# Attention score tiles in a ring of three PSUM banks, with the turned maxima in the ring and one bank for the V products

## What was changed

The two score banks become three (0, 1 and 7). Every score tile and every turned block of maxima takes the next place (slot) of one ring through these banks, and one semaphore, `slot_used`, counts what ACT has read out of the ring. The turned maxima are copied out by ACT and no longer by DVE. The V products of both query halves use bank 6 alone, so the first V product of a half waits until ACT has copied the half before it out. In the units that begin a half (`v % BT == 0`) both parts of the V product stand together, behind the third score tile and the second chunk. ACT copies the V result out ahead of the unit's first exponential, no longer in the middle of the unit. GpSimd's masking and the store of the turned maxima wait on the new semaphore.

```diff
+
+
+SLOTS = GH * UNITS + HALF
+S_BANKS = (0, 1, 7)
+
+
+def slot_of(u, head, ahead=True):
+
+    return 1 + GH * u + head + (u > LAG) + (u > BT + LAG and ahead)
+
+
+def turn_slot(g, qh):
+
+    if qh:
+        return GH * (LAG + 1) + 1
+    return 0 if isinstance(g, int) and g == 0 else GH * (BT + LAG + 1) + 2 - SLOTS
 
 
...
-                sp.wait_ge(mT_copied, n + 1)
+                sp.wait_ge(slot_used, SLOTS * (GROUPS * a + g) + turn_slot(g, qh) + 1)
...
             def turn_max(a, g, qh):
                 n = HALF * (GROUPS * a + g) + qh
                 pe.wait_ge(mparts_ready, n + 1)
-                if not isinstance(g, int) or n >= 2:
-                    pe.wait_ge(ctx_copied, n - 1)
-                pe.sem_inc(turn_started, 1)
-                pe.transpose(psum[:, PV_BANK + qh, :].bitcast(BF16)[0:CPH * PARTS, 0:P], mparts[:, qh].rearrange("p a c i -> p (a c i)"),
+                slot = SLOTS * (GROUPS * a + g) + turn_slot(g, qh)
+                if slot >= len(S_BANKS):
+                    pe.wait_ge(slot_used, slot - len(S_BANKS) + 1)
+                bank = psum[:, S_BANKS[slot % len(S_BANKS)], :].bitcast(BF16)
+                pe.transpose(bank[0:CPH * PARTS, 0:P], mparts[:, qh].rearrange("p a c i -> p (a c i)"),
                              ident_bf[:]).then_inc(mT_ready, 1)
 
-            def scores(a, g, buf, u, head):
+            def scores(a, g, buf, u, head, ahead):
 
                 qh, kt = divmod(u, BT)
-                n = GH * (UNITS * (GROUPS * a + g) + u) + head
+                slot = SLOTS * (GROUPS * a + g) + slot_of(u, head, ahead)
                 if head == 0 and u == 0:
                     pe.wait_ge(st_loaded[buf], loads(GROUPS * a + g, buf))
                 if head == 0 and kt == 0:
                     pe.wait_ge(mrow_loaded, 32 * (HALF * (GROUPS * a + g) + qh + 1))
-                if not isinstance(g, int) or n >= 2:
-                    pe.wait_ge(exp_done, n - 1)
+                if slot >= len(S_BANKS):
+                    pe.wait_ge(slot_used, slot - len(S_BANKS) + 1)
                 lo = PAR * (head % 2)
-                pe.matmul(psum[:, head % 2, :],
+                pe.matmul(psum[:, S_BANKS[slot % len(S_BANKS)], :],
                           k_st[lo:lo + PAR, buf, 0 if a else head // 2, kt * P:(kt + 1) * P],
                           q_st[lo:lo + PAR, buf, head // 2, qh * BANK:(qh + 1) * BANK],
                           start=True, stop=True).then_inc(st_ready, 1)
 
-            def times_v(a, g, buf, u, part):
+            def times_v(a, g, buf, u, part, ahead):
                 qh, kt = divmod(u, BT)
                 if part == 0:
                     if a == 1 and u in MASKED_UNITS:
                         pe.wait_ge(masked, MPG * g + MASKED_UNITS.index(u) + 1)
                     else:
-                        pe.wait_ge(exp_done, GH * (UNITS * (GROUPS * a + g) + u + 1))
+                        pe.wait_ge(slot_used, SLOTS * (GROUPS * a + g) + slot_of(u, GH - 1, ahead) + 1)
                     if u == 0:
                         pe.wait_ge(vaug_ready, GROUPS * a + g + 1)
-                    if kt == 0:
-                        pe.wait_ge(mT_copied, HALF * (GROUPS * a + g) + qh + 1)
+                    if kt == 0 and HALF * (GROUPS * a + g) + qh:
+                        pe.wait_ge(ctx_copied, HALF * (GROUPS * a + g) + qh)
                 cols = slice(part * BANK // 2, (part + 1) * BANK // 2)
                 for head in range(GH):
-                    mm = pe.matmul(psum[head * VW:(head + 1) * VW, PV_BANK + qh, cols], vaug[:, buf, kt, head, :],
+                    mm = pe.matmul(psum[head * VW:(head + 1) * VW, PV_BANK, cols], vaug[:, buf, kt, head, :],
                                    probs[:, u % PRING, head, cols], start=(kt == 0 and part == 0),
                                    stop=(kt == BT - 1), skip_group_check=True)
                 if part == 1:
                         turn_max(a, g + 1, 0)
                     if not ahead and u >= UNITS - BT:
                         project_tile(a, u - (UNITS - BT))
+                    v = (u - LAG) % UNITS
+                    of = (a, g, buf, v) if u >= LAG else (a, g - 1, 1 - buf, v)
                     for step in range(2):
-                        scores(a, g, buf, u, 2 * step)
+                        scores(a, g, buf, u, 2 * step, ahead)
                         if ahead:
                             max_scores(a, g + 1, 1 - buf, 2 * u + step)
-                        scores(a, g, buf, u, 2 * step + 1)
-                        if u >= LAG:
-                            times_v(a, g, buf, u - LAG, step)
-                        elif not first:
-                            times_v(a, g - 1, 1 - buf, UNITS + u - LAG, step)
+                        if u < LAG and first:
+                            scores(a, g, buf, u, 2 * step + 1, ahead)
+                        elif v % BT:
+                            scores(a, g, buf, u, 2 * step + 1, ahead)
+                            times_v(*of, step, ahead or u < LAG)
+                        else:
+                            if step:
+                                times_v(*of, 0, ahead or u < LAG)
+                                times_v(*of, 1, ahead or u < LAG)
+                            scores(a, g, buf, u, 2 * step + 1, ahead)
...
-            def exps(a, g, u, first):
+            def exps(a, g, u, ahead):
                 G = GROUPS * a + g
                 if not isinstance(g, int) or UNITS * G + u >= PRING:
                     act.wait_ge(pv_done, UNITS * G + u - PRING + 1)
                 for head in range(GH):
-                    if head == GH // 2:
-                        if u == LAG and not first:
-                            copy_ctx(a, g - 1, 1)
-                        if u == BT + LAG:
-                            copy_ctx(a, g, 0)
                     act.wait_ge(st_ready, GH * (UNITS * G + u) + head + 1)
-                    act.activation(probs[:, u % PRING, head, :], psum[:, head % 2, :], ACT.Exp,
-                                   scale=SCALE).then_inc(exp_done, 1)
+                    act.activation(probs[:, u % PRING, head, :],
+                                   psum[:, S_BANKS[slot_of(u, head, ahead) % len(S_BANKS)], :], ACT.Exp,
+                                   scale=SCALE).then_inc(slot_used, 1)
+
+            def copy_turned(a, g, qh):
+                n = HALF * (GROUPS * a + g) + qh
+                act.wait_ge(mT_ready, n + 1)
+                if not isinstance(g, int) or n >= 2:
+                    act.wait_ge(mrow_stored, 16 * (n - 1))
+                bank = psum[:, S_BANKS[turn_slot(g, qh) % len(S_BANKS)], :].bitcast(BF16)
+                act.copy(mT[:, qh, :], bank[0:CPH * PARTS, 0:P]).then_inc(slot_used, 1)
 
             def copy_ctx(a, g, qh):
                 n = HALF * (GROUPS * a + g) + qh
                 act.wait_ge(pv_done, UNITS * (GROUPS * a + g) + (qh + 1) * BT)
                 if not isinstance(g, int) or n >= 2:
                     act.wait_ge(ctx_stored, 16 * (n - 1))
-                act.copy(ctx_sb[:, qh, :], psum[:, PV_BANK + qh, :]).then_inc(ctx_copied, 1)
-
-            def group(a, g, first=False):
+                act.copy(ctx_sb[:, qh, :], psum[:, PV_BANK, :]).then_inc(ctx_copied, 1)
+
+            def group(a, g, first=False, ahead=True):
                 for u in range(UNITS):
-                    exps(a, g, u, first)
+                    if u == LAG and not first:
+                        copy_ctx(a, g - 1, 1)
+                    if u == BT + LAG:
+                        copy_ctx(a, g, 0)
+                    if u == LAG + 1:
+                        copy_turned(a, g, 1)
+                    if u == BT + LAG + 1 and ahead:
+                        copy_turned(a, g + 1, 0)
+                    exps(a, g, u, ahead)
...
+                copy_turned(a, 0, 0)
                 group(a, 0, first=True)
                 with act.Fori(0, (GROUPS - 2) // 2) as i:
                     group(a, 2 * i + 1)
                     group(a, 2 * i + 2)
-                group(a, GROUPS - 1)
+                group(a, GROUPS - 1, ahead=False)
                 copy_ctx(a, GROUPS - 1, 1)
 
...
-            def copy_turned(a, g, qh):
-                n = HALF * (GROUPS * a + g) + qh
-                dve.wait_ge(mT_ready, n + 1)
-                if not isinstance(g, int) or n >= 2:
-                    dve.wait_ge(mrow_stored, 16 * (n - 1))
-                dve.tensor_copy(mT[:, qh, :], psum[:, PV_BANK + qh, :].bitcast(BF16)[0:CPH * PARTS, 0:P]).then_inc(mT_copied, 1)
-
-            def group(a, g, ahead=True):
-                for u in range(UNITS):
-                    for c in (2 * u, 2 * u + 1):
-                        if ahead:
-                            maxima(a, g + 1, c)
-                    if u == LAG + 1:
-                        copy_turned(a, g, 1)
-                    if u == BT + LAG + 1 and ahead:
-                        copy_turned(a, g + 1, 0)
+            def group(a, g):
```

(21 more changed lines are left out.)

## The computation

```python
x = x + attn_a(layernorm(x))      # softmax(q k^T / sqrt(8)) v, 32 heads of size 8, then @ Wo + bo
x = x + ffn(layernorm(x))         # (2-of-4 sparsified silu(x wg) * (x wu)) @ w_down
x = x + attn_b(layernorm(x))      # 8 key heads for 32 query heads; -1e10 where i-128 <= j < i
x = x + ffn(layernorm(x))
```

## The kernel as it stood

| what | value |
|---|---|
| device time, median of 3 runs | 1928.19 us |
| profiled execution, its own time / its span | 1924.11 us / 1922.4 us |
| busy in the span: PE, DVE, ACT | 93%, 80%, 67% |
| first attention, 200 to 400 us: PE, DVE, ACT busy | 200.00, 193.63, 179.47 us |
| second attention, 1200 to 1400 us: PE, DVE, ACT busy | 200.00, 194.57, 179.71 us |
| last group of the first attention, 720 to 765 us: PE, DVE, ACT busy | 42.53, 5.89, 32.08 us |
| copy of turned maxima (L878), 48x128 bf16 | 64 times, median 210 ns |
| granted TensorE clock, share of full speed, 200 to 400 us | 1.00 |

### One profiled run, no edit

One profiled execution on the slowest core, in us unless ns is written; L12 is line 12 of the kernel. 1 busy time (PEld: TensorE's weight loads), 2 busy tenths in 40 slices (PEclk: granted clock), 3 DMA queues, 4 the chain that ended last, 5 costly groups with the idle time before them and its releaser, 6 DMA issues.

```text
span 1922.4 us, 39114 instructions
## 1 busy us (share of the span) xinstructions
PE 1789.5 (93%) x13872; PEld 723.2 (38%) x13872; DVE 1544.1 (80%) x2214; ACT 1281.8 (67%) x2350; POOL 271.4 (14%) x613
## 2 busy tenths in 40 slices
PE   5679999999999999899876999999999999988998
PEld 3312322222222223577552222223222232245766
DVE  6599999999999991465648999999999999526644
ACT  3148898888888886222221888888889898852210
POOL 4000000000000000000011232233222332210000
PEclk9769999999999999899996899999999999989999
DMA  6823343233532311100024132223322231110000
GB/s 221 256 43 61 60 83 67 54 60 60 85 70 54 60 44 42 55 1 1 33 51 143 38 69 44 49 45 67 58 50 50 45 73 33 57 61 0 11 11 23
DMA packets 71997, 114.67 MB, mean 60 GB/s; under 512 B 12336, under 2 KB 27696, under 8 KB 71856
## 3 DMA queue, kind: packets, MB, share of 16 engines
q1 hardware_dynamic: 71856, 112.63, 26.6%
HBM read 71.96 MB, written 40.63 MB: 59 GB/s over the span
## 4 chain that ended last, share of the span: by engine, by line
PE 83%; DVE 9%; issue 3%; ACT 3%; DMA 2%; SPq 1%; DVEq 0%; POOLq 0%; ACTq 0%
PE psum L526 29%; PE psum L508 23%; PE psum L483 11%; PE psum L581 10%; PE psum L599 4%; DVE mneg L864 2%; ACT area L708 2%; PE psum L454 1%; PE psum L559 1%; DVE xn L870 1%; DMA k_stacks<-area 1%; PE psum L439 1%; DVE area L921 1%; DVE area L937 1%; DVE area L929 1%
## 5 line engine op out<-in xcount | busy, mean ns | idle before, releaser
L708 ACT ACTIVATE area<-psum 128x512 f32<-128x512 f32 x2048 | 1113.5, 596 | 157.7 <-PE psum L508 128.3
L508 PE MATMUL psum<-area 64*128 64x512 bf16 x2048 | 726.6, 388 | 11.5 <-ACT area L708 5.8
L526 PE MATMUL psum<-area 128*32 128x256 f32 x8192 | 653.9, 391 | 0.1
L483 PE MATMUL psum<-area 64*128 64x512 bf16 x2048 | 611.7, 396 | 36.9 <-DVE mneg L870 17.8
L864 DVE TENSOR_REDUCE mneg<-psum 128x1 f32<-128x1024 f32 x512 | 608.7, 1223 | 25.2 <-PE psum L483 6.7
L870 DVE CUSTOM_DVE_ANT_0 xn<-psum,band 128x1024 f32<-128x1024 f32 x512 | 609.9, 1222 | 19.3 <-PE psum L483 3.0
L508 PEld LDWEIGHTS psum<-area 64*128 64x128 bf16 x2048 | 187.3, 92 | 641.0 <-ACT area L708 563.1
L526 PEld LDWEIGHTS psum<-area 128*32 128x32 f32 x8192 | 161.9, 108 | 234.9 <-issue 232.7
L913 DVE TENSOR_TENSOR area<-psum,area 128x512 f32<-128x512 f32 x64 | 43.6, 690 | 149.7 <-PE psum L581 144.7
L732 ACT ACTIVATE area<-psum 128x512 f32<-128x512 f32 x64 | 38.2, 597 | 183.4 <-PE psum L581 183.4
L581 PE MATMUL psum<-xnT,wg 128*128 128x512 f32 x256 | 131.6, 639 | 27.9 <-DVE area L913 23.6
(11 more groups left out here) (67 smaller groups left out, 744.9 us busy)
## 6 DMA issues: line engine op xcount, KB each, us to landing
ctx_rows<-area SPq DMA_DIRECT2D x64, 256.0 KB, 3.7
area<-q_stacks SPq DMA_DIRECT2D x32, 384.0 KB, 7.9
area<-k_stacks SPq DMA_DIRECT2D x64, 192.0 KB, 6.6
area<-q_stacks_b SPq DMA_DIRECT2D x32, 384.0 KB, 6.1
area<-q_stacks SPq DMA_DIRECT2D x32, 192.0 KB, 3.7
area<-q_stacks_b SPq DMA_DIRECT2D x32, 192.0 KB, 3.3
area<-ctx_rows SPq DMA_DIRECT2D x16, 256.0 KB, 4.5
area<-inv_rows SPq DMA_DIRECT2D x16, 256.0 KB, 5.1
```

The source lines that it names most:

```text
L483: mm = pe.matmul(psum[:, 2 + 2 * (c % 2) + half, :], q_max[lo:lo + PAR, buf, head, tile * P:(tile + 1) * P], k_max[lo:lo + PAR, buf, 0 if ...
L508: pe.matmul(psum[:, head % 2, :], k_st[lo:lo + PAR, buf, 0 if a else head // 2, kt * P:(kt + 1) * P], q_st[lo:lo + PAR, buf, head // 2, qh ...
L526: mm = pe.matmul(psum[head * VW:(head + 1) * VW, PV_BANK + qh, cols], vaug[:, buf, kt, head, :], probs[:, u % PRING, head, cols], start=(k ...
L708: act.activation(probs[:, u % PRING, head, :], psum[:, head % 2, :], ACT.Exp, scale=SCALE).then_inc(exp_done, 1)
```

## A guess before measuring

The prediction took DVE's reductions as the limit in 30 of 32 groups, with ACT second. It summed 7.8 + 8 - 5, about 11 us saved, to 1917 us, with a range of 1906 to 1930 us.

## Timing with the edit

The edit saved 3.5% of the run time.

The kernel after takes 1860.18 us (median of 4 runs, 1859.42 to 1862.49) against 1927.7 us of the kernel before in the same comparison. The ratio is 0.9651 with a 95% interval of 0.9638 to 0.9665: 67.5 us less, six times the gain that was forecast. The profiled execution has a span of 1859.0 us against 1922.4 us.

The account below looks back on a forecast made before the run.

Parts of the forecast that it names:

- DVE sets the pace: In 30 of the 32 groups DVE goes between reductions without a gap; sixteen take 19.64 us of a 19.77 us half group.
- 7.8 us for the copy taken from DVE: Moving the copy of turned maxima off DVE saves 0.13 us in each of 60 half groups, 7.8 us.
- ACT as the second limit at 2.24 us a unit: Four exponentials take 2.24 us a unit; with the copy ACT needs 18.6 us a half group against 19.64, so not limiting.
- 8 us in the two last groups: Last group of each attention, without reductions: a third bank lets PE put scores ahead, saving 4 us a group, 8 in all.
- 5 us off for the new order where a half begins: Both V parts between two chunks, then the turn, may delay DVE's next chunk; 0.08 us lost per 60 half groups, 5 us.
- one V bank adds a wait for ACT's copy of the V result: Where a half begins, the single V bank adds a wait for ACT's copy of 0.59 us; counted within the 5 us.
- "slower" case: Paired V parts and turn outlast DVE's lead: 0.4 us per half group, 24 us against 16 gained, 1936 us; slower chance 0.15.

## Review

### Why the prediction was wrong

The prediction forecast 1917 us, 11 us less; 67.5 us less was measured. The direction was right, the size was not, and the main reason for the gain was missing from its sum: of the two savings that it added up one was nought, and the other, the last groups, was worth 13.4 us. What follows counts in half groups, as the forecast did: a half group is eight units, from one copy of the V result to the next.

**The main cause.** Before, two PSUM banks for the score tiles set the pace. PE could not start a score tile until ACT had exponentiated the tile two before it, and the V product stood in PE's queue behind the tile that waited. That loop, exponential, score tile, V product, score tile, exponential, took 2.45 us a unit, whatever DVE did. The third bank takes the wait out, and a middle unit falls to 2.21 us. It is shown from two sides. The kernel after with the ring cut back to two banks took 2001.8 us against 1860.2 us, and its middle units were at 2.45 us again. And the kernel before with half of the V product's columns left out of six of its eight key tiles took 1846.4 us, 79.6 us less, with its two banks kept.

**"DVE sets the pace", the step that failed.** The prediction took DVE for the limit, since sixteen reductions of 1.22 us filled 19.64 us without an idle time being told. But recorded reductions overlap: with nothing beside them, at the start of the attention in the same trace, they start 1.132 us apart. In the groups they started 1.234 us apart, so DVE stood for 0.1 us in each. Nor did PE wait for a single reduction of the kernel before between 200 and 400 us. With reductions over half the width the kernel before kept its half group of 19.77 us to 0.01 us. Because of this step the prediction held the half group's other 19.64 us for fixed, and it fell to 18.78 us in the first attention and from 19.78 to 19.13 us in the second: 49 us over the first 15 groups of both attentions, of which the prediction had 7.8 - 5, that is 3 us.

**7.8 us for the copy taken from DVE.** This term is nought. The kernel before with the copy moved to ACT alone took 0.9995 of the time, interval 0.9984 to 1.0006.

**ACT as the second limit at 2.24 us a unit.** ACT did take the copy over without becoming the limit, as forecast. The 2.24 us were a pace and not a cost, however: in the last group of the kernel after four exponentials take 2.07 us from the first's start to the last's end, so they start (2.07 - 0.59) / 3 = 0.49 us apart.

**8 us in the two last groups.** Right in mechanism, too small in size: from its first exponential to its last V copy the last group takes 6.9 us less in the first attention and 6.5 us less in the second, 13.4 us together. A unit with a projection tile fell from 3.57 to 3.08 us, 0.5 us where 0.3 us was estimated. The prediction saw the loop of two banks here, where no reductions run, and took it for a matter of these two groups alone. Nearly the same unit there, 2.51 us, with no reduction beside it, was the hint that DVE was not what made the 2.45 us elsewhere.

**5 us off for the new order where a half begins.** Right that it costs, mis-sized: 23 us. With the V parts put apart again and the rest of the change kept, the kernel took 1837.2 us against 1860.2 us. The two parts in one piece (1.07 us of PE) hold back a score tile and the next chunk for the maxima, and a chunk that waits for DVE stands ahead of them. ACT stands for 0.49 and 0.25 us and DVE for 0.24 and 0.25 us in each half group; with half-width reductions ACT's 0.49 us is gone. The other half of this term, that one V bank adds a wait for ACT's copy of the V result, shows with the parts apart: PE's first V product of a half then waits 0.42 us for it. The order of the change hides that wait and costs more than it. The forecast's "slower" case rested on the same order of the V parts and was nearly right on its price, 24 us; it was wrong on what stood against it.

**What bounds the kernel now.** Half-width reductions, which saved nothing in the half groups before, take them from 18.78 and 19.13 us to 18.4 us after. In the first attention DVE at 1.131 us a reduction needs 16 x 1.131 = 18.1 us, and between the waits where a half begins it goes at just that pace. PE and ACT together need 18.4 us, which is what is left with half-width reductions. The two limits are close. ACT alone is not one: in the middle units its exponentials start 0.55 us apart on average, and 0.49 us was possible.

Left open: how the remaining parts of the change (one V bank, ACT's V copy ahead of the unit) divide between them what they cost or bring. No run undoes them alone, as the third bank takes its room from the second V bank. With the V parts apart a half group of the first attention takes 18.4 us too, and the single V bank's wait of 0.42 us is within it. Whether what PE and ACT need together is PE's own work or again a loop of the two is open too.

### What to carry to other kernels

Take an engine for the limit only if its instructions start as close together as they do elsewhere in the same trace with nothing beside them, and if the engines that feed it wait for it; recorded durations that fill the time don't prove it. When two engines wait for each other in every round, add up the loop through both, with what stands in the in-order queue behind the waiting instruction, and see whether the sum is the round. One more buffer in such a ring can be worth many times the work that a change moves from engine to engine, and it also sets how much reordering the queue can bear: the order with the paired V parts cost 23 us with three banks, and with two banks the kernel that has it was 76 us slower than before.

### What the runs showed of the hardware

- A DVE reduction of 128x1024 from PSUM is recorded with 1.22 us and can start every 1.132 us; one of 128x512 is recorded with 0.69 us. The waits in between go untold when they are short: starts 1.15 and 1.30 us apart in turn carried no bracket, while a wait told as 0.21 us on ACT did.
- An exponential of 128x512 is recorded with 0.60 us and can start every 0.49 us.
- Lag across engines in this kernel: 0.42 us from a score tile's start on PE to its exponential's start on ACT, 0.64 us from an exponential's start to the start of the score tile that reuses its bank. Both are parts of the loop, and together they are 43% of it.
